# A layer of attention and experts on eight cores: opening stage written out, and five late loads moved

## The chip, the cores and the metric

The kernel runs on the 8 cores of one Trainium2 chip. Each core takes one of the eight sequences of the batch, 2048 rows by 2048 columns, with all weights, and no core waits for another. The metric is the device time in microseconds (us) of the slowest core, median of several runs.

## What is computed

```python
# per core: x is [2048, 2048] f32; 16 heads of 128; 8 experts of rank 64
def layer(x):
    n = layernorm(x)
    q, k, v = n @ W_Q[h].T, n @ W_K[h].T, n @ W_V[h].T          # for each head h
    pattern = softmax(where(causal, -1e9, q @ k.T / sqrt(128)))
    x = x + sum_h (pattern @ v) @ W_O[h].T
    m = layernorm(x)
    p = softmax(m @ Wr.T + br)                                  # 8 experts
    e, w = argmax(p), max(p)
    return x + w * ((m @ A[e].T) @ B[e].T) / 64
```

## The kernel before, in words

Rows are worked in 16 tiles of 128. The five engines and the DMA queues run one hand-written program each, tied by semaphores: an engine does its instructions in the order of its block and waits where a count is not yet reached. There is no scheduler, so that order is the schedule.

**Opening stage (0 to 107 us).** For each row tile t: SP asks for x (`x_load`, L1005, 1 MB a tile, six buffers `xst`); DVE takes statistics (`ln_stats`, four BN_STATS and one BN_AGGR); POOL makes the scale and shift (`ln_scale`, L842 to L846, three small operations); ACT applies them (`ln_apply`, L748, into one of four buffers `xnb`). Tiles 0 to 9 (`TURN` = 10) are then transposed by PE (L504, 16 matmuls against the identity into a `sc` bank) and copied to `xnT` by DVE (`xT_evac`, L573). Tiles 10 to 15 are transposed by DMA from SP (`x_turn`, L1089), one after the other and behind all of SP's x loads. PE meanwhile computes V of the first pair of heads for each tile (`v_unit`, L383, 16 matmuls of 256 columns) and K and Q of head 0 for four tiles at a time (`qk_unit`, L394, 16 matmuls of 512 columns), both into the two `acc` banks, which ACT empties (L753, L761, L763). All orders are loops over t: PE does transposition t, then V of t-2, then for odd t from 5 one K or Q unit. The weights come over POOL's queue with a cast to bf16: V's (`wvp`) once half of x tile 0 is there and ahead of `ln_scale(0)`, K's and Q's (`load_first`, L870) behind `ln_scale(4)`.

**Attention (107 to 1017 us).** `order_of` gives each head's order of tiles; a tile's step is scores (L414), row maximum on DVE, exp on ACT (L781), normalization on DVE (L628), a DMA transposition of the probabilities from SP (`p_turn`, L1014, pT<-pbig or pT<-psmall) and, by the table `PVS`, P times V (`pv`, L431). Between them PE does the next head's K, Q and V. Weights and constants come over POOL's queue, z (the heads' outputs) goes to DRAM and comes back as `zin`.

**End of attention.** In heads 14 and 15 SP issues, behind the transposition of each step, one piece of a late load (`late_loads`): residual tile 0, the expert weights `faT`, z pair 0, residual tiles 1 and 2 (`xt_load`, four pieces of 256 KB each), z pair 1 (`load_z`, four pieces), the rest of `faT`. POOL, once step 12 of head 15 has its first exp, issues all of residual tile 3, does `g_scale(0)`, issues residual tile 4, does `g_scale(1)`, issues z pair 2, waits for the first DMA transposition of the second layer norm (`g_T[0]`), and issues residual tile 5 (L908 and L897). The names xt0 to xt5 count tiles in the order of the last stage. PE ends with out_proj(2, 0), pv(126), out_proj(2, 1), pv(127), out_proj(2, 2), out_proj(2, 3). pv(127) needs the transposed probabilities of tile 15, the last transposition.

**Last stage (to the end).** For each tile PE does the output projection (`out_proj`, L456, four chunks of 16 matmuls), the experts' first product (L468, L472) of a tile three back, and the second (L493); DVE adds to `xt`, POOL stores. `out_proj(4, 0)` is the first to need z pair 2.

## Time and profile before

| | |
|---|---|
| median of 3 runs | 1329.36 us (1324.63, 1329.36, 1333.21) |
| the profiled execution, its own time | 1330.86 us |
| its span (slowest core, core 2) | 1329.3 us; the other cores 1313.7 to 1328.5 |
| busy, share of the span | PE 96%, PEld 57%, DVE 60%, ACT 43%, POOL 19% |

PE is TensorE's matmul, PEld its weight load (beside the matmul), DVE VectorE, ACT ScalarE, POOL GpSimd, SP SyncE, which here only issues DMAs; SPq and POOLq are those engines' own issuing. A row of the timeline has start, duration, engine, line, operation, output<-inputs, shape and count, and in brackets the idle time of the engine just before and what ended it. The chain of waits is followed back from the last instruction: each piece is what the next one had to wait for. The granted clock of TensorE is given as a share of 2.4 GHz: 1.00 is that, 0.50 is 1.2 GHz.

### The profile page before, as it was taken

To read this page: it belongs to the slowest core of one execution; us is meant where nothing else is said; L and a number is where in the kernel's file an instruction comes from. 1 tells how busy PE (TensorE), PEld (TensorE's weight loads), DVE (VectorE), ACT (ScalarE), POOL (GpSimd) and SP (SyncE) were. 2 spreads that over 40 slices of the span, in tenths; PEclk is the share of its full clock that TensorE was granted. 3 is DMA by queue.
4 is the path that set the end of the run, shared out by engine and by line. 5 is a ranking of instruction groups with operands and counts; after the bars stand their busy time and mean duration, and the time that the engine had idled before them with its cause. 6 is when DMAs were issued, how large, how long until landed. Compare 5 with 4: busy or idle time off the path is not lost.

```text
span 1329.3 us, 26100 instructions; the slowest of 8 cores (1313.7 to 1329.3 us)
## 1 busy us (share of the span) xinstructions
PE 1269.8 (96%) x7936; PEld 758.4 (57%) x7936; DVE 801.9 (60%) x2014; ACT 574.1 (43%) x1218; POOL 252.2 (19%) x522
## 2 busy tenths in 40 slices
PE   2899999999999999999999999999995999999998
PEld 2655666666666666656666665556552555555555
DVE  4735666666666666666666667676682455454446
ACT  3544555555555555555555555565531101011010
POOL 1221212121121211112121100100011132323212
PEclk9899999999999999999999999999998999999999
DMA  8996999999999999999999968975997654645435
GB/s 248 298 167 84 136 134 134 131 139 132 138 137 135 136 128 144 136 127 135 140 133 137 141 97 127 142 127 118 179 184 153 147 155 130 170 138 160 128 92 178
DMA packets 408486, 192.65 MB, mean 145 GB/s; under 512 B 342016, under 2 KB 391936, under 8 KB 406304
## 3 DMA queue, kind: packets, MB, share of 16 engines
q1 hardware_dynamic: 358400, 117.92, 49.4%
q0 software_dynamic: 49952, 73.07, 36.1%
q8 instruction: 69, 1.13, 0.4%
q14 instruction: 65, 0.53, 0.2%
HBM read 121.21 MB, written 28.87 MB: 113 GB/s over the span
## 4 chain that ended last, share of the span: by engine, by line
PE 85%; DMA 6%; DVE 3%; ACT 2%; SPq 2%; issue 2%; DVEq 0%; POOL 0%; ACTq 0%; POOLq 0%
PE acc L394 29%; PE acc L383 15%; PE sc L456 14%; PE acc L431 8%; PE sc L414 8%; DMA pT<-pbig 3%; PE sc L468 2%; PE sc L472 2%; PE acc L493 2%; PE sc L493 2%; DMA xst<-x 2%; PE acc L456 2%; ACT pbig L781 1%; SPq L1014 1%; DMA wqk<-wk 1%
## 5 line engine op out<-in xcount | busy, mean ns | idle before, releaser
L394 PE MATMUL acc<-xnT,wqk 128*128 128x512 bf16 x2048 | 464.4, 380 | 3.0 <-DMA wqk<-wk 3.0
L394 PEld LDWEIGHTS acc<-xnT,wqk 128*128 128x128 bf16 x2048 | 199.2, 98 | 229.3 <-issue 5.9
L781 ACT ACTIVATE pbig<-sc,nmx 128x1024 bf16<-128x1024 f32 (+7 forms) x256 | 234.7, 923 | 72.5 <-DVE nmx L612 46.4
L383 PE MATMUL acc<-wvp,xnT 128*128 128x256 bf16 x2048 | 247.0, 275 | 3.6 <-DMA xnT<-xnb 3.2
L383 PEld LDWEIGHTS acc<-wvp,xnT 128*128 128x128 bf16 x2048 | 199.2, 98 | 56.7 <-issue 15.1
L599 DVE TENSOR_REDUCE negm<-sc 128x1 f32<-128x896 f32 (+5 forms) x196 | 134.8, 688 | 151.7 <-PE sc L414 151.1
L456 PE MATMUL sc<-woT,zin 128*128 128x512 bf16 x840 | 191.3, 380 | 3.4 <-DMA zin<-zd 3.4
L414 PE MATMUL sc<-kT,qT 128*128 128x512 bf16 (+3 forms) x640 | 159.3, 347 | 4.2 <-ACT pbig L781 3.1
L431 PE MATMUL acc<-pT,vs 128*128 128x256 bf16 x1024 | 134.2, 275 | 13.9 <-DMA pT<-pbig 12.2
L753 ACT ACTIVATE vs<-acc 128x256 bf16<-128x256 f32 x128 | 48.9, 382 | 211.5 <-PE acc L383 211.3
L456 PEld LDWEIGHTS sc<-woT,zin 128*128 128x128 bf16 x840 | 82.3, 98 | 99.7 <-issue 4.7
L610 DVE TENSOR_REDUCE negm<-sc 128x1 f32<-128x1024 f32 x112 | 136.7, 1221 | 0.6
L431 PEld LDWEIGHTS acc<-pT,vs 128*128 128x128 bf16 x1024 | 99.2, 98 | 44.6 <-issue 23.2
L635 DVE TENSOR_TENSOR xt<-sc,xt 128x512 f32<-128x512 f32 x56 | 38.7, 692 | 137.6 <-PE sc L456 137.6
L781 ACT ACTIVATE psmall<-sc,nmx 128x256 bf16<-128x256 f32 (+7 forms) x128 | 94.8, 741 | 48.0 <-DVE nmx L603 34.0
L794 ACT ACTIVATE expl<-lg,lmn 128x8 f32<-128x8 f32 x16 | 4.8, 300 | 255.6 <-DVE lmn L656 255.6
L628 DVE TENSOR_SCALAR pbig<-pbig,rinv 128x1280 bf16<-128x1280 bf16 (+7 forms) x128 | 81.5, 636 | 14.3 <-DVE rinv L623 0.9
L414 PEld LDWEIGHTS sc<-kT,qT 128*128 128x128 bf16 x640 | 56.7, 98 | 39.6 <-issue 8.4
L865 POOL DMA_DIRECT2D wqk<-wq x60 | 31.7, 530 | 211.6 <-ACT pbig L781 138.2
L865 POOL DMA_DIRECT2D wqk<-wk x56 | 29.9, 535 | 181.0 <-ACT pbig L781 155.5
L908 POOL DMA_DIRECT2D xt<-x x52 | 28.0, 546 | 167.2 <-ACT psmall L781 104.1
L621 DVE TENSOR_TENSOR ssum<-sums 128x1 f32<-128x1 f32 x128 | 20.2, 158 | 63.7 <-ACT pbig L781 63.2
(89 smaller groups left out, 1242.2 us busy)
## 6 DMA issues: line engine op xcount, KB each, us to landing
xst<-x SPq DMA_DIRECT2D x15, 1024.0 KB, 17.3
out<-xt POOLq DMA_DIRECT2D x60, 256.0 KB, 3.0
xt<-x POOLq DMA_DIRECT2D x52, 256.0 KB, 4.2
woT<-wo POOLq DMA_DIRECT2D x64, 128.0 KB, 6.4
wqk<-wq POOLq DMA_DIRECT2D x60, 128.0 KB, 4.9
zd<-zs SPq DMA_DIRECT2D x120, 64.0 KB, 4.4
wvp<-wv POOLq DMA_DIRECT2D x56, 128.0 KB, 4.9
wqk<-wk POOLq DMA_DIRECT2D x56, 128.0 KB, 5.0
```

The lines of the kernel that those rows point to most:

```text
L383: mm = pe.matmul(acc[b][:, 0:256], xnT[:, j, dc, c:c+128], wvp[pair % 2][:, dc, :], start=(dc == 0), stop=(dc == DC-1))
L394: mm = pe.matmul(acc[b][:, 0:512], wqk[:, n % 3, dc, :], xnT[:, j, dc, :], start=(dc == 0), stop=(dc == DC-1))
L414: mm = pe.matmul(sc[n % 3][:, o:o+k1-k0], qT[h % 2][:, tile*128:(tile+1)*128], kT[h % 2][:, k0:k1], start=True, stop=(k1 < keys or h not i ...
L431: pe.matmul(acc[b][:, 0:256], vs[(h // 2) % 2][:, blk, e0:e0+128], blocks[:, blk, :], start=(blk == 0), stop=False)
L456: mm = pe.matmul(o_bank(i, dmc), z, woT[:, h, dmc*512:(dmc+1)*512], start=(h == 0), stop=(h == NH-1))
L493: mm = pe.matmul(y_bank[dmc], hmT[:, i % 2, q, :], fbB[:, q, dmc*512:(dmc+1)*512], start=(q == 0), stop=(q == 3))
L599: then_own(dve.tensor_reduce(negm[:, r, 0:1], sc[n % 3][:, 0:o], axis=AX.X, op=ALU.min))
L610: then_own(dve.tensor_reduce(negm[:, r, 2:3], sc[n % 3][:, 0:1024], axis=AX.X, op=ALU.min))
L628: dve.tensor_scalar(rows, rows, rinv[:, q:q+1], None, op0=ALU.mult).then_inc(s_nrm, 1)
L753: act.activation(vs[pair % 2][:, tile, :], acc[bank_of[("v", pair, tile)]][:, 0:256], AF.Copy).then_inc(v_ev, 1)
L781: act.activation(p_rows(seq)[:, beg:end], sc[n % 3][:, 0:end-beg], AF.Exp, bias=nmx[:, seq % 4:seq % 4 + 1], scale=-1.0, accum_out=sums[:, ...
L865: pool.dma_start(out=wqk[:, n % 3, 4*q:4*q+4].rearrange("p c e -> p (c e)"), in_=src[n // 2, :, 512*q:512*q+512]).then_inc(wqk_ld[n % 3], 16)
```

## The change

Two edits.

**The opening stage** is a list instead of loops. Fourteen tiles are transposed by PE and copied by DVE; only tiles 12 and 13 (`TURNED`) by DMA. K and Q of head 0 come in ten units (`QK_FIRST`): the first four of 256 columns, so that the first needs tiles 0 and 1 only. x tile 0 is loaded in two halves and not four quarters, and its layer norm is applied in four pieces, each releasing four of PE's transpositions. POOL does `ln_scale(0)` ahead of V's weights, and asks for K's and Q's behind `ln_scale(2)` and its constants. V of tile 15 is last on PE, behind the last K and Q.

**The late loads.** On SP z pair 1 and residual tile 2 change places. On POOL residual tile 3 goes out one piece at a time at steps 7, 9, 11 and 13 of head 15; z pair 2 and residual tile 4 go behind the wait for `g_T[0]`, with residual tile 5.

```diff
+QK_FIRST = ((0, 0, 256), (1, 0, 256), (0, 256, 512), (1, 256, 512), (0, 512, 1024), (1, 512, 1024),
+            (0, 1024, 1536), (1, 1024, 1536), (0, 1536, 2048), (1, 1536, 2048))
+TURNED = (12, 13)
-TURN = 10
...
@@ PE
+            def turn(i):
+                if i:
+                    pe.wait_ge(ln_app, i)
+                if xT_rank(i) >= 3:
+                    pe.wait_ge(xT_ev, xT_rank(i) - 2)
+                for dc in range(DC):
+                    if i == 0 and dc % 4 == 0:
+                        pe.wait_ge(ln_app0, dc // 4 + 1)
+                    mm = pe.transpose(sc[xT_rank(i) % 3][:, 64*dc:64*dc+64].bitcast(BF16),
+                                      xnb[:, i % 4, dc*128:(dc+1)*128], idb[:])
+                mm.then_inc(xT_mm, 1)
+
+            def qk_first(i):
+                mat, beg, end = QK_FIRST[i]
+                for tile in range(beg // 128, end // 128):
+                    turned(tile)
+                qk_unit(0, i)
+
+            turn(0)
+            turn(1)
+            v_first(0)
+            turn(2)
+            turn(3)
+            qk_first(0)
...
@@ DVE
-            for t in range(NT + 2):
-                if t < NT:
-                    ln_stats(t)
-                if 2 <= t < TURN + 2:
-                    xT_evac(t - 2)
+            ln_stats(0)
+            xT_evac(0)
+            ln_stats(1)
+            ln_stats(2)
+            ln_stats(3)
+            xT_evac(1)
+            ln_stats(4)
+            xT_evac(2)
+            xT_evac(3)
+            ln_stats(5)
+            xT_evac(4)
+            ln_stats(6)
...
@@ POOL
-            pool.wait_ge(x_q[2], 16)
-            pool.dma_start(out=wvp[0][:].rearrange("p c e -> p (c e)"), in_=wv_d[0]).then_inc(wv_ld[0], 16)
...
             ln_scale(0)
+            load_v0()
             ln_scale(1)
+            pool.wait_ge(x_q[1], 16)
             ln_scale(2)
-            ln_scale(3)
-            for t in range(4, NT):
+            constants()
+            load_first(0)
+            load_first(1)
+            for t in range(3, 13):
                 ln_scale(t)
...
-            at_step(15, 12)
             for q in range(4):
+                at_step(15, 7 + 2 * q)
                 xt_load(3, q)
             g_scale(0)
+            g_scale(1)
+            pool.wait_ge(g_T[0], 16)
+            for q in range(4):
+                load_z(2, q)
             for q in range(4):
                 xt_load(4, q)
-            g_scale(1)
-            for q in range(4):
-                load_z(2, q)
-            pool.wait_ge(g_T[0], 16)
             for q in range(4):
                 xt_load(5, q)
...
@@ SP
                 elif 21 <= n < 25:
-                    xt_load(2, n - 21)
+                    load_z(1, n - 21)
                 elif 25 <= n < 29:
-                    load_z(1, n - 25)
+                    xt_load(2, n - 25)
...
-            for t in range(TURN, NT):
-                x_turn(t)
+            x_turn(12)
+            x_turn(13)
```

The order on PE at the start of the program, before; `sc<-idb,xnb` is a transposition, `acc<-wvp_51,xnT` a V unit, `acc<-xnT,wqk` a K or Q unit:

```order
L504 MATMUL sc<-idb,xnb 128x128 x48
L383 MATMUL acc<-wvp_51,xnT 128x256 x16
L504 MATMUL sc<-idb,xnb 128x128 x16
L383 MATMUL acc<-wvp_51,xnT 128x256 x16
L504 MATMUL sc<-idb,xnb 128x128 x16
L383 MATMUL acc<-wvp_51,xnT 128x256 x16
L504 MATMUL sc<-idb,xnb 128x128 x16
L383 MATMUL acc<-wvp_51,xnT 128x256 x16
L394 MATMUL acc<-xnT,wqk 128x512 x16
```

and of the change:

```order
L526 MATMUL sc<-idb,xnb 128x128 x32
L402 MATMUL acc<-wvp_51,xnT 128x256 x16
L526 MATMUL sc<-idb,xnb 128x128 x32
L413 MATMUL acc<-xnT,wqk 128x256 x16
L402 MATMUL acc<-wvp_51,xnT 128x256 x32
L526 MATMUL sc<-idb,xnb 128x128 x16
L413 MATMUL acc<-xnT,wqk 128x256 x16
L402 MATMUL acc<-wvp_51,xnT 128x256 x16
L413 MATMUL acc<-xnT,wqk 128x256 x16
L526 MATMUL sc<-idb,xnb 128x128 x16
```

The first K unit stood behind six transpositions and four V units, and now stands behind four transpositions and one V unit; the transposition of tile 4 stands behind it.

The order on POOL at the end of attention, before; `xt3` to `xt5` are residual tiles 3 to 5, `zin` is z pair 2:

```order
L908 DMA xt3_72<-x 128x512 [waits s_exp,qk_mm,v_mm]
L908 DMA xt3_72<-x 128x512 x3
L854 TENSOR_TENSOR vare_85<-mv_81,epsv_83 128x1 [waits g_aggr]
...
L908 DMA xt4_73<-x 128x512 [waits v_mm]
L908 DMA xt4_73<-x 128x512 x3
L854 TENSOR_TENSOR vare_85<-mv_81,epsv_83 128x1 [waits g_aggr]
...
L897 DMA zin_44<-zd 128x1024 [waits zs_st0,zs_st1,zs_st2,zs_st3,o_mm]
...
L908 DMA xt5_74<-x 128x512 [waits g_T0,pT_big0,pT_big1,pT_big2]
```

and of the change:

```order
L1043 DMA xt3_72<-x 128x512 [waits s_exp,qk_mm,v_mm]
L1043 DMA xt3_72<-x 128x512 [waits s_exp] x3
L989 TENSOR_TENSOR vare_85<-mv_81,epsv_83 128x1 [waits g_aggr]
...
L989 TENSOR_TENSOR vare_85<-mv_81,epsv_83 128x1 [waits g_aggr]
...
L1032 DMA zin_44<-zd 128x1024 [waits g_T0,zs_st0,zs_st1,zs_st2,zs_st3,o_mm]
...
L1043 DMA xt4_73<-x 128x512 [waits v_mm]
L1043 DMA xt4_73<-x 128x512 x3
L1043 DMA xt5_74<-x 128x512 [waits pT_big0,pT_big1,pT_big2]
```

xt4 and zin stood ahead of the wait for `g_T0` and now stand behind it; nothing else on POOL moved there.

The order on SP over the last steps of attention, before; a row with pT is a step's transposition, with 128 times its number of key blocks:

```order
L1014 DMA_TRANSPOSE pT0_67<-psmall_66 128x4x128
L1033 DMA zin_44<-zd 128x1024
L1014 DMA_TRANSPOSE pT0_67<-pbig_65 128x14x128
L1033 DMA zin_44<-zd 128x1024
L1014 DMA_TRANSPOSE pT1_68<-psmall_66 128x2x128
L1033 DMA zin_44<-zd 128x768
L1014 DMA_TRANSPOSE pT1_68<-pbig_65 128x15x128
L1039 DMA faT_45<-fab 128x1040
L1014 DMA_TRANSPOSE pT1_68<-psmall_66 128x1x128
L1039 DMA faT_45<-fab 128x1040
L1014 DMA_TRANSPOSE pT1_68<-pbig_65 128x16x128
L1039 DMA faT_45<-fab 128x1040 x3
```

and of the change:

```order
L1156 DMA_TRANSPOSE pT0_67<-psmall_66 128x4x128
L1201 DMA xt2_71<-x 128x512
L1156 DMA_TRANSPOSE pT0_67<-pbig_65 128x14x128
L1201 DMA xt2_71<-x 128x512
L1156 DMA_TRANSPOSE pT1_68<-psmall_66 128x2x128
L1201 DMA xt2_71<-x 128x512
L1156 DMA_TRANSPOSE pT1_68<-pbig_65 128x15x128
L1181 DMA faT_45<-fab 128x1040
L1156 DMA_TRANSPOSE pT1_68<-psmall_66 128x1x128
L1181 DMA faT_45<-fab 128x1040
L1156 DMA_TRANSPOSE pT1_68<-pbig_65 128x16x128
L1181 DMA faT_45<-fab 128x1040 x3
```

Between the same transpositions stands a residual piece where a z piece stood; z pair 1 went out four steps earlier. The `faT` pieces did not move.

## Rows read from the trace of the kernel before

**Rows 1.** Span and mean granted clock of two of the eight cores.
```profile
core 1: 1313.7 us, clock 0.997
core 2: 1329.3 us, clock 0.991
```

**Rows 2.** Waits, 0 to 110 us, core 2: us in total, times, longest.
```profile
PE sc L504 <- ACT xnb L748: 26.3, 7, 15.3
```

**Rows 3.** Window, length, busy us: PE, PEld, DVE, ACT, POOL; clock, DMA share, GB/s.
```profile
0.00:110.00 110.00, 76.48 (x565) 52.69 (x566) 56.00 (x94) 43.98 (x42) 26.54 (x82) 0.95 0.89 220
```

**Rows 4.** Timeline of the opening, core 2: start, us, engine, line, operation.
```profile
13.07 2.09 ACT L748 ACTIVATE xnb<-xst,nmr,rstd 128x2048 bf16<-128x2048 f32 x1 [9.73 <-POOL nmr L846]
...
29.88 2.46 DVE L565 BATCH_NORM_STATS2 bst<-xst 128x6 f32<-128x512 f32 x4
...
40.46 1.16 DVE L573 COPY xnT<-sc 128x2048 bf16<-128x2048 bf16 x1
...
46.53 5.30 PE L394 MATMUL acc<-xnT,wqk 128*128 128x512 bf16 x16 [2.97 <-DMA wqk<-wk]
...
107.37 1.02 PE L414 MATMUL sc<-kT,qT 128*128 128x512 bf16 x4 [1.05 <-ACT qT L761]
```

**Rows 5.** Chain of waits, 0 to 108 us, core 2: start, us, what.
```profile
34.83 11.56 DMA wqk<-wk
...
54.76 1.05 PE sc L504 x16
...
57.56 3.47 PE acc L394 x16
...
70.19 3.49 PE acc L383 x32
```

**Rows 6.** DMA issues, 0 to 110 us: count, KB each, median us to landing.
```profile
wqk<-wk POOLq DMA_DIRECT2D x2, 512.0 KB, 10.0
...
wqk<-wq POOLq DMA_DIRECT2D x1, 512.0 KB, 17.2
...
xnT<-xnb SPq DMA_TRANSPOSE x6, 6.6
```

**Rows 7.** Waits of PE, 940 us to the end, core 2.
```profile
PE acc L431 <- DMA pT<-pbig: 11.2, 2, 9.9
PE sc L456 <- DMA zin<-zd: 3.4, 1, 3.4
```

**Rows 8.** Timeline of the end of attention, core 2.
```profile
989.09 2.23 POOL L908 DMA_DIRECT2D xt<-x  x4 [0.22 <-issue]
...
992.44 7.42 SPq L1014 DMA_TRANSPOSE pT<-pbig  x1
...
998.52 0.75 DVE L628 TENSOR_SCALAR pbig<-pbig,rinv 128x2048 bf16<-128x2048 bf16 x1
...
1002.52 4.83 SPq L1014 DMA_TRANSPOSE pT<-pbig  x1
...
1017.87 3.36 PE L431 MATMUL acc<-pT,vs 128*128 128x256 bf16 x15 [9.91 <-DMA pT<-pbig]
...
1025.48 3.40 PE L456 MATMUL sc<-woT,zin 128*128 128x512 bf16 x15
...
1028.65 2.12 POOL L908 DMA_DIRECT2D xt<-x  x4 [24.27 <-issue]
```

**Rows 9.** Timeline of PE, the same place on core 1.
```profile
1005.17 1.80 PE L431 MATMUL acc<-pT,vs 128*128 128x256 bf16 x15 [1.66 <-DMA pT<-pbig]
```

**Rows 10.** DMA issues, 940 to 985 us, core 2.
```profile
pT<-pbig SPq DMA_TRANSPOSE x7, 4.6
```

**Rows 11.** DMA, 1000 to 1020 us, core 2: totals, a queue's share, an issue.
```profile
DMA packets 4721, 3.27 MB, mean 163 GB/s; under 512 B 3838, under 2 KB 3838, under 8 KB 4718
...
q0 software_dynamic: 304, 0.98, 29.7%
...
zin<-zd POOLq DMA_DIRECT2D x1, 192.0 KB, 13.7
```

More of the change, by code:

```diff
@@ L81, in v_need, with xT_rank, turn_count @@
     return 16 * pair + 1 + max(v_index(pair, tile) for tile in range(last + 1))
+def xT_rank(t):
+    return sum(i not in TURNED for i in range(t))
+def turn_count(t):
+    return sum(i % 4 == t % 4 for i in TURNED if i <= t)
 def chunks_of(tile):
@@ L153, in take @@
         banks[key] = len(banks) % 2
-    for t in range(NT + 2):
-        if t >= 2:
-            take(("v", 0, t - 2))
-        if 5 <= t < NT and t % 2:
-            take(("qk", 0, (t - 5) // 2))
-    take(("qk", 0, 6))
-    take(("qk", 0, 7))
+    for kind, i in FIRST_UNITS:
+        take((kind, 0, i))
     for seq in range(256):
@@ L200, in build_program @@
         ln_nm = sem("ln_nm")
+        ln_app0 = sem("ln_app0")
+        xT_tr = [sem(f"xT_tr{i}") for i in range(4)]
         ln_app = sem("ln_app")
@@ L203, in build_program @@
         xT_ev = sem("xT_ev")
-        xT_tr = [sem(f"xT_tr{i}") for i in range(4)]
         wqk_ld = [sem(f"wqk_ld{i}") for i in range(3)]
@@ new lines, in _ @@
+            turn(1)
[3 more added lines that the diff above has]
+            qk_first(0)
+            v_first(1)
+            v_first(2)
+            turn(4)
+            qk_first(1)
+            v_first(3)
+            qk_first(2)
+            turn(5)
+            v_first(4)
+            qk_first(3)
+            turn(6)
+            v_first(5)
+            turn(7)
+            v_first(6)
+            turn(8)
+            v_first(7)
+            qk_first(4)
+            turn(9)
@@ L517, in _ @@
+            qk_first(5)
+            v_first(8)
+            turn(10)
+            turn(11)
+            v_first(9)
+            v_first(10)
+            v_first(11)
+            qk_first(6)
+            v_first(12)
+            qk_first(7)
+            turn(14)
+            v_first(13)
+            turn(15)
+            v_first(14)
+            qk_first(8)
+            qk_first(9)
+            v_first(15)
             for seq in range(256):
@@ L797, in _ @@
             act.activation(idw[:], idb[:, 0:1], AF.Identity)
-            for t in range(NT + 3):
-                if t < NT:
-                    ln_apply(t)
-                if t >= 3:
-                    v_evac(0, t - 3)
-                if 6 <= t <= NT and t % 2 == 0:
-                    qk_evac(0, (t - 6) // 2)
+            ln_apply(0)
+            ln_apply(1)
+            ln_apply(2)
+            ln_apply(3)
+            v_evac(0, 0)
+            ln_apply(4)
+            qk_evac(0, 0)
+            v_evac(0, 1)
+            v_evac(0, 2)
+            qk_evac(0, 1)
+            ln_apply(5)
+            qk_evac(0, 2)
+            v_evac(0, 3)
+            ln_apply(6)
+            qk_evac(0, 3)
+            v_evac(0, 4)
+            ln_apply(7)
+            v_evac(0, 5)
+            ln_apply(8)
+            v_evac(0, 6)
+            v_evac(0, 7)
+            ln_apply(9)
+            qk_evac(0, 4)
+            ln_apply(10)
+            ln_apply(11)
+            v_evac(0, 8)
+            qk_evac(0, 5)
+            ln_apply(12)
+            v_evac(0, 9)
+            v_evac(0, 10)
+            ln_apply(13)
+            v_evac(0, 11)
             qk_evac(0, 6)
+            ln_apply(14)
+            v_evac(0, 12)
+            ln_apply(15)
             qk_evac(0, 7)
+            v_evac(0, 13)
+            v_evac(0, 14)
+            qk_evac(0, 8)
+            qk_evac(0, 9)
+            v_evac(0, 15)
             for seq in range(256):
@@ L918, in at_step, with load_v0, constants @@
                 pool.wait_ge(s_exp, chunk_id(16 * h + k, 0) + 1)
+            def load_v0():
+                pool.dma_start(out=wvp[0][:].rearrange("p c e -> p (c e)"), in_=wv_d[0]).then_inc(wv_ld[0], 16)
+            def constants():
+                for e in range(NE):
+                    pool.memset(desc[:, e:e+1], float(NE - e))
+                pool.memset(maskU[:], 0.0).then_inc(c_mask, 1)
+                pool.wait_ge(c_mask, 1)
+                pool.affine_select(maskU[:], maskU[:], [[-1, 128]], ALU.is_ge, MASKED,
+                                   base=0, channel_multiplier=1).then_inc(c_mask, 1)
             pool.memset(epsv[:], EPS)
```

138 lines of the change are left out of this document (79 added, 59 removed).

## The prediction

> **What bounds the kernel now.** I read the cores first. The slowest, core 2, spans 1329.3 us and core 1, with the same program, 1313.7 [rows 1]: something in this program costs one core 16 us and another nothing, and the time is that of the unlucky core. Then PE's waits, since PE is busy 96% of the span. They stand in two places only. In the opening stage PE is busy 76.48 of 110 us [rows 3]; it waits 26.3 us for the layer norm of single tiles, 15.3 of them before the first [rows 2], and 2.97 for K's weights [rows 4]. At the end of attention it waits 3.4 us for z pair 1 and 9.9 us for the transposed probabilities of tile 15 [rows 7]. The timeline shows what that second wait is: the rows of tile 15 are normalized by 998.52 + 0.75 = 999.3, but SP is held by the issue of the transposition before (7.42 us from 992.44), issues the last one at 1002.52, and PE gets it at 1017.87 [rows 8]. On core 1 the same wait is 1.66 us [rows 9]. Behind the long wait TensorE runs at half clock, 3.36 us for the 15 matmuls that take 1.80 on core 1 [rows 8, 9]. Between the two places PE has no wait worth naming, so I cost the 900 us between them at nothing: the order there doesn't change, and the `acc` banks alternate as before (26 units in the opening, and not 24).
>
> **The opening, part by part.** Before, the first K unit begins at 46.53, held by K's weights: issued at 34.83, landed 11.56 us later [rows 5]. From there the stage is PE's, and attention starts at 107.37 [rows 4].
>
> *When the weights are asked for.* Before, the issue comes 34.83 - 29.88 = 4.95 us after the statistics of tile 4 begin [rows 4, 5]. Now it is behind those of tile 2. Tile 0: ACT starts at 13.07 as before and its 2.09 us are cut in four, so that PE's 16 transpositions run beside them and end near 15.5; but DVE now copies tile 0 (1.16 us [rows 4]) ahead of the statistics of tile 1, so tile 1 is done near 19.5. That is a loss for tile 1 of some 3 us, and it delays nothing that PE needs before K's weights. Statistics of tile 2 start at 19.5, plus 4.95, plus 1.1 for the constants that now stand ahead (an estimate, ten short operations): K's weights are issued at 25.5, 9 us sooner. V's weights go out some 3 us later than before, ahead of them in the same queue.
>
> *When they land.* Below, the median of the two K transfers is 10.0 [rows 6], so the second took 8.4; above, Q's weights, issued with K's, took 17.2 [rows 6]. I take K's own 11.56 [rows 5], since the queues are as full as they were (share 0.89 of the DMA engines over the stage [rows 3]): 37.1.
>
> *What PE does from there.* V of tile 0 and the transpositions of tiles 0 to 3 are done some 3 us before. After 2.97 us of idling the first K unit took 5.30 and not 3.47 us [rows 4, 5], and I charge the same 1.7 again. Units from the chain: a transposition 1.05, a K or Q unit 3.47, two V units 3.49, so one 1.745, and half a K or Q unit, of the same shape, the same [rows 5]. K half 1.75 + two V 3.49 + transposition of tile 4 1.05 + 1.7 for the clock: 45.2. From here PE's list is 9 transpositions (9.45), 13 V and 3 half units (16 x 1.745 = 27.9) and 6 full units (20.8): 58.2, to 103.4. Cover: DVE still has 10 x 2.75 + 10 x 1.16 = 39 us, to 84, some 8 us ahead of PE's last transposition; ACT is busy 44 of 110 us [rows 3]. If that cover is gone, each tile costs PE up to 1 us. The four further transpositions (4.2 us of PE, 4.6 of DVE) are in these sums; they replace DMA transpositions of 6.6 us each, one after the other [rows 6]. Two stay, and tile 12's is asked for near 77 and needed near 84: 0.5 for that. Attention starts at 103.9. V of tile 15 stands behind the last Q unit, so the 1.05 us wait for Q's eviction [rows 4] is covered. **Gain 3.5 us**, between -2.2 (weights after 17.2) and 7.
>
> **The end of attention, part by part.** z pair 1 goes out four steps sooner, so its 3.4 us wait goes; residual tile 2, late by as much, is used by DVE only after out_proj(2, 0), and four pieces have 10 us. Residual tile 3 in pieces is not needed before 1025. With z there in time PE is ready for pv(127) at 1017.87 - 9.91 - 3.4 = 1004.6. So the 3.4 us are worth nothing unless the transposition is sooner too: that is what is late next.
>
> *When tile 15 lands.* Around it POOL had eight residual pieces and z pair 2 in flight: the second four residual pieces are issued at 989.09 [rows 8], and in 1000 to 1020 POOL's packets take 29.7% of the engines [rows 11]. All but one residual piece are gone from there. SP's own packets stay: tiles 14, 0 and 15, residual tile 2 where z was, and the `faT` pieces. I expect SP's long issue to shrink so that the last one goes out as soon as the rows are normalized, at 999.4. Bounds for its landing: 4.6, the median of the pT<-pbig just before [rows 10], and 15.2, as now (1002.52 to 1017.87, less a tenth for the semaphore [rows 8]). I take 7.6: nearer to the lower row, as nothing of POOL's is left, but this is the largest of all and two `faT` pieces are ahead. It lands at 1007.0. pv(127) then takes 1.85 at full clock [rows 9], out_proj(2, 2) 3.47 [rows 5]: out_proj(2, 3) begins at 1012.5, where now it begins at 1025.48 [rows 8]. **Gain 13.0 us**, between 3 (landing 15.2 after 999.4) and 15.4 (PE never waits).
>
> *What is queued behind.* POOL's wait for g_T[0] now holds z pair 2 and residual tiles 4 and 5, and then g_scale(2). Before, POOL got there at 1028.65, 7.5 us after pv(127) [rows 8]; now near 1016.5. out_proj(4, 0) needs z pair 2 after six chunks and one experts_in (as many matmuls as two V units, 3.5, and 0.6 for the turn), 6 x 3.47 + 4.1 = 24.9 us behind pv(127), at 1033.9: 17.4 us for a transfer that took 13.7 [rows 11]. Covered, cost nothing; the price without cover is below.
>
> **Sum.** 1330.86 (the profiled execution) - 3.5 - 13.0 = 1314.4. That execution lies 1.5 above the median of the runs, so 1313 for the median. A check from the other side: core 1, with hardly any of the waits at the end, spans 1313.7; less 3.5 and with the 1.5 us around the span that is 1312, and the slowest of eight lies a little above.
>
> **The rivals.**
>
> *Only POOL's share comes back.* Taking POOL's packets away gives back 29.7% and no more: the landing becomes 15.2 x 0.703 = 10.7, at 1010.1, 3.1 later than I say: 1316. The Trainium skill, DMA: Bandwidth & Descriptors, section Issuing engines are not separate DMA queues, says that DMAs of all issuing engines run on the same 16 engines and interleave; by that rule this is what moving POOL's loads can give, and rows 11 have the share. Against it: the issue of tile 14, 7.42 us, and the landing of tile 15 are both far above the row of just before, when SP's queue alone was in use.
>
> *SP's own queue makes the wait.* Tile 14, three residual pieces and `faT` keep SP's issue at 1002.52, and the landing is 10.7 from there: 1013.2, an idle PE for 9 us, and the half clock again (3.36 for 1.80, and 0.8 in the next chunk): 1313 + 6.2 + 2.4 = 1322. For it: 4.83 us for the last issue itself [rows 8]. Against it: core 1 waits 1.66 with the same queue.
>
> *The weights are no sooner.* K's weights take 17.2 like Q's, as three weight transfers and x share the engines: first K unit at 42.7, and since DVE's copy of tile 4 is behind PE's unit everything moves with it, 5.6 us: 1319.
>
> *Slower: the burst behind g_T[0].* z pair 2, residual tiles 4 and 5, 2 MB of the experts' second weights and two transpositions, 5.9 MB, are all asked for within some 10 us. It decides once z pair 2 takes over 17.4 us from its issue. At the 163 GB/s of 1000 to 1020 us [rows 11] the burst is 36 us long; if z came last in it, out_proj(4, 0) would stand 19 us: 1332, slower than before, and 1352 if z pair 3, behind it in the same queue, pays again. For it: 13.7 is close to 17.4. Against it: z is first in its queue and under 1 MB.
>
> **How the numbers follow.** Forecast (1309 to 1317) 0.47; POOL's share, 1316, 0.16; SP's own queue, 1322, 0.15; weights no sooner, 1319, 0.11; the burst 0.05, of which 0.03 is paid twice; better than forecast (K's weights and the transposition both 3 us sooner, 1307) 0.06. A measurement of this kernel tells about 1% from no change, that is 1316.1 and 1342.7. Faster by over 1%: 0.42 of the forecast, half of the share rival and the better case, 0.56; slower by over 1%: 0.03; within 1% the rest, 0.41. The range, 1306 to 1325, leaves out the burst and the outer ends.
>
> **What would show it right or wrong.** First K unit of 256 columns at 37 (right from 34 to 40), attention from 104, PE without a wait of over 1 us between 46 and 103. At the end: no wait for zin; the last DMA_TRANSPOSE of pT issued before 1001 - 3.5 and landed within 10 us; pv(127) at full clock; no wait of PE for zin or of DVE for xt near out_proj(4, 0). The spread of the cores' spans, now 15.6 us, shrinks to some 5. The prediction is wrong if the slowest core still waits over 5 us for pT<-pbig, if the first K unit comes after 42, or if a new wait stands in the last stage.

## The result, and the profile after

| | before | after |
|---|---|---|
| median | 1326.99 us, 4 runs (1324.12 to 1333.21) | 1312.33 us, 4 runs (1308.79 to 1319.52) |
| the profiled execution | 1330.86 us, slowest core 1329.3 | 1319.52 us, slowest core 1317.8 |
| attention starts, median of the 8 cores (range) | 107.3 (107.1 to 110.2) | 102.7 (101.5 to 104.4) |
| pv(127) starts after that, the worst core | 910.5 | 898.3 |

The ratio of the times is 0.9892, with an interval of 0.985 to 0.9933: 1.1% faster. In what follows, an execution in which the cores of one die show a lower granted clock and take over 1% longer counts in a kernel's median, but not in its ratio, its core median or its spread. The profiled execution is the slowest of the four of after, 7.2 us over their median. The cores of after, those that matter below:

```profile
core 0: 1304.9 us, clock 0.997
...
core 2: 1309.0 us, clock 0.997
core 3: 1317.8 us, clock 0.994
...
core 6: 1312.3 us, clock 0.997
```

They still lie 12.9 us apart (15.6 before), where core 3 is the slow one and the next, core 6, is 5.5 us ahead. So there are two questions: what the change gained on every core, and what core 3 has that the others have not. I read core 3 as core 2 of before was read. The opening first: PE's waits, then the stage's window.

```profile
PE sc L526 <- ACT xnb L845: 13.7, 1, 13.7
PE sc L526 <- ACT xnb L848: 7.9, 1, 7.9
PE acc L413 <- DMA wqk<-wk: 3.6, 1, 3.6
```

```profile
0.00:110.00 110.00, 82.21 (x675) 60.82 (x676) 62.40 (x102) 47.57 (x51) 26.54 (x82) 0.97 0.77 201
```

PE is busy 82.21 of 110 us where it was 76.48 [rows 3]; part of that is attention's work, which now begins inside the window. It waits 13.7 us for the first tile and 7.9 for the second, 21.6 against 26.3 [rows 2], and 3.6 for K's weights, 2.97 before [rows 4]. The timeline has where these stand:

```profile
16.49 1.23 DVE L642 COPY xnT<-sc 128x2048 bf16<-128x2048 bf16 x1 [5.36 <-PE sc L526]
17.63 2.46 DVE L634 BATCH_NORM_STATS2 bst<-xst 128x6 f32<-128x512 f32 x4
...
24.29 1.86 PE L526 MATMUL sc<-idb,xnb 128*128 128x128 bf16 x16 [7.90 <-ACT xnb L848]
...
26.02 0.62 POOL L1005 DMA_DIRECT2D wqk<-wk  x1 [0.17 <-issue]
...
38.02 3.57 PE L413 MATMUL acc<-xnT,wqk 128*128 128x256 bf16 x16 [3.64 <-DMA wqk<-wk]
...
41.39 4.77 PE L402 MATMUL acc<-wvp,xnT 128*128 128x256 bf16 x32
...
45.99 1.06 PE L526 MATMUL sc<-idb,xnb 128*128 128x128 bf16 x16
...
104.42 1.03 PE L434 MATMUL sc<-kT,qT 128*128 128x512 bf16 x4
```

The rows tell the whole opening. DVE's copy of tile 0 (16.49) stands ahead of the statistics of tile 1 (17.63), which had been waiting behind it; PE then idles 7.90 us for tile 1 (24.29). POOL asks for K's weights at 26.02, 8.8 us sooner than at 34.83 [rows 5], and they land in time for 38.02, 8.5 us sooner than 46.53 [rows 4]. That first K unit takes 3.57 us for 16 matmuls of 256 columns, which take 1.91 at full clock: it begins after 3.64 us of idling, and the two V units behind it still take 4.77, where [rows 5] has 3.49 for two. From 45.99 PE has no wait left, and attention starts at 104.42, where it was 107.37 [rows 4].

The end of attention and the last stage, PE's waits from 940 us on:

```profile
PE sc L476 <- DMA zin<-zd: 5.1, 1, 5.1
PE acc L451 <- DMA pT<-pbig: 2.5, 2, 1.4
```

```profile
995.14 2.30 SPq L1156 DMA_TRANSPOSE pT<-pbig  x1
...
1001.37 1.80 PE L451 MATMUL acc<-pT,vs 128*128 128x256 bf16 x15 [1.43 <-DMA pT<-pbig]
...
1006.51 3.40 PE L476 MATMUL sc<-woT,zin 128*128 128x512 bf16 x15
...
1010.41 2.21 POOL L1032 DMA_DIRECT2D zin<-zd  x4 [12.96 <-PE sc L476]
...
1032.82 5.42 PE L476 MATMUL sc<-woT,zin 128*128 128x512 bf16 x15 [5.11 <-DMA zin<-zd]
```

The wait for the transposed probabilities of tile 15 is gone but for 1.43 us (9.91 before [rows 8]). SP issues the last transposition at 995.14 and not at 1002.52, in 2.30 us and not 4.83, and pv(127) starts 6.2 us later at full clock, 1.80 us against 3.36. The first `zin` chunk of out_proj(2, 3) begins at 1006.51, where it was 1025.48: 19.0 us sooner, 3.0 of them from the opening. But 7.1 of the 19 are given back at once. PE stands 5.11 us at 1032.82, in out_proj(4, 0), for z pair 2, which POOL asked for at 1010.41, and the clock is down behind that wait: 5.42 us for 15 matmuls that take 3.40 at 1006.51, 2.0 more. The transfer itself, `zin` of POOL between 1000 and 1015 us:

```profile
L1032 POOL DMA_DIRECT2D zin<-zd x4: 536/537/622, 1010.4 to 1012.1; - x4
...
  PE sc L476: 5.1, 1
...
DMA to landing us min/median/max: 8.9/14.3/20.5
```

The four go out from 1010.4 to 1012.1; if the last of them is the one that takes 20.5, it lands at 1032.6, just ahead of PE's 1032.82. On core 6 the same wait is 2.8 us, on the other six there is none; their pieces took at most 7.1 to 13.0 us. All of core 3, from 107.37 and 1330.86 of before: opening 3.0, up to out_proj(2, 3) 16.0 more, new wait and its clock -7.1, together 11.9, where the executions differ by 11.3.

### The profile page after: what moved, and what is told of

It reads as the page before. It is cut to its first block, busy times and chain, and to the rows that moved or that the text cites. A ratio compares the mean times of both kernels' runs of the same rounds, so it can differ in the third digit from the quotient of the medians.

```text
span 1317.8 us, 26345 instructions; the slowest of 8 cores (1304.9 to 1317.8 us)
## 1 busy us (share of the span) xinstructions
PE 1271.4 (96%) x8032; PEld 764.6 (58%) x8032; DVE 806.8 (61%) x2018; ACT 575.7 (44%) x1223; POOL 252.1 (19%) x522
## 4 chain that ended last, share of the span: by engine, by line
PE 86%; DMA 5%; DVE 4%; issue 2%; ACT 2%; POOL 0%; SPq 0%; DVEq 0%; ACTq 0%; POOLq 0%
PE acc L413 31%; PE acc L402 16%; PE sc L476 13%; PE acc L451 8%; PE sc L434 8%; PE acc L513 2%; PE sc L513 2%; PE sc L488 2%; PE sc L492 2%; ACT pbig L881 2%; DMA pT<-pbig 2%; DMA zin<-zd 2%; DMA wqk<-wk 1%; PE sc L526 1%; DMA pT<-psmall 1%
## 5 line engine op out<-in xcount | busy, mean ns | idle before, releaser
L413 PE MATMUL acc<-xnT,wqk 128*128 128x512 bf16 (+1 forms) x2080 | 464.8, 377 | 3.7 <-DMA wqk<-wk 3.6
L413 PEld LDWEIGHTS acc<-xnT,wqk 128*128 128x128 bf16 x2080 | 202.4, 98 | 227.2 <-issue 5.0
L697 DVE TENSOR_SCALAR pbig<-pbig,rinv 128x1280 bf16<-128x1280 bf16 (+7 forms) x128 | 81.5, 637 | 14.2 <-DVE rinv L692 0.8
L861 ACT ACTIVATE qT<-acc 128x512 bf16<-128x512 f32 (+1 forms) x65 | 38.3, 590 | 43.5 <-PE acc L413 43.4
```

The source lines that it names most:

```text
L413: mm = pe.matmul(acc[b][:, 0:end-beg], wqk[:, n % 3, dc, :], xnT[:, beg // 512, dc, beg % 512:beg % 512 + end - beg], start=(dc == 0), sto ...
L697: dve.tensor_scalar(rows, rows, rinv[:, q:q+1], None, op0=ALU.mult).then_inc(s_nrm, 1)
```

## The experiments

**What was open.** Theory 1: POOL's burst of loads (z pair 2, residual tiles 3 and 4) around 990 us held SP's issue and the last transposition, and taking it away is the gain at the end. Its rival: the exchange on SP, z pair 1 four steps sooner, is what gains. Theory 2: in the opening, the gain is that K's weights are asked for sooner. Its rival: it is that PE and not DMA transposes tiles 10, 11, 14 and 15, so that nothing waits for the DMA any more. Theory 3: the new wait, for z pair 2, is the price of the burst behind `g_T[0]`. Its rival: chance in one core of one execution. An expectation tells its theories in its own words, and where it letters them, by its own letters.

Two numbers beside the median of the slowest core help here, since that one hangs on the unluckiest of eight. Both are over the runs that count for the ratio: the *core median* (the median span of all cores) and the *spread* (slowest less fastest core, median of the runs). Up to four kernels were measured in a group, on one chip, with their own runs of before; each group had another chip, so kernels are best compared within a group.

| kernel | median us (runs) | ratio to before, interval | core median | spread |
|---|---|---|---|---|
| before, group 1 | 1333.72 (19) | | 1319.4 | 15.6 |
| open_alone | 1318.1 (4) | 0.9873, 0.9809 to 0.9938 | 1309.8 | 10.9 |
| late_alone | 1322.09 (10) | 0.9914, 0.9871 to 0.9956 | 1314.8 | 7.8 |
| pool_alone | 1320.75 (4) | 0.9889, 0.982 to 0.9959 | 1315.7 | 7.4 |
| swap_alone | 1331.85 (10) | 1.0006, 0.9974 to 1.0038 | 1320.5 | 16.0 |
| before, group 2 | 1335.85 (19) | | 1320.5 | 20.1 |
| change_again | 1319.37 (5) | 0.9897, 0.985 to 0.9944 | 1309.5 | 10.3 |
| z_sooner | 1310.8 (4) | 0.9848, 0.9803 to 0.9894 | 1307.0 | 5.0 |
| w_late | 1324.34 (10) | 0.9938, 0.991 to 0.9967 | 1316.2 | 9.6 |
| turn_all | 1325.7 (10) | 0.9946, 0.9922 to 0.997 | 1319.0 | 8.9 |
| before, group 3 | 1331.87 (13) | | 1320.9 | 15.7 |
| both | 1310.08 (4) | 0.9839, 0.9779 to 0.9898 | 1303.5 | 8.2 |
| fb_spread | 1316.87 (5) | 0.9875, 0.9814 to 0.9935 | 1307.2 | 8.0 |
| copy_later | 1311.81 (4) | 0.9854, 0.9798 to 0.9911 | 1302.9 | 9.0 |
| z_sooner_2 | 1313.54 (10) | 0.9868, 0.9836 to 0.9901 | 1307.9 | 6.2 |

### The two parts, each alone: open_alone, late_alone

open_alone is the changed kernel with POOL's and SP's late loads as before:

```diff
-            for q in range(4):
-                at_step(15, 7 + 2 * q)
-                xt_load(3, q)
-            g_scale(0)
-            g_scale(1)
-            pool.wait_ge(g_T[0], 16)
-            for q in range(4):
-                load_z(2, q)
-            for q in range(4):
-                xt_load(4, q)
+            at_step(15, 12)
+            for q in range(4):
+                xt_load(3, q)
+            g_scale(0)
+            for q in range(4):
+                xt_load(4, q)
+            g_scale(1)
+            for q in range(4):
+                load_z(2, q)
+            pool.wait_ge(g_T[0], 16)
...
-                    load_z(1, n - 21)
+                    xt_load(2, n - 21)
...
-                    xt_load(2, n - 25)
+                    load_z(1, n - 25)
```

> The opening of the change with the late loads as before. My theory (the two edits work on different waits and add up): attention starts near 103 to 104.5 us on every core, 3 to 4 us sooner than before, and the waits at the end of attention are those of before, up to 10 us for pT on one or two cores; 3.5 us faster than before, about 1323. Rival (the long wait at the end hangs on how the opening leaves the queues): the wait for pT goes or halves, and the time is under 1318.

Measured: 1318.1, and 9.6 us off the core median. Attention starts at 101.5 to 105.1 on the eight cores (median 103.8). At the end the longest single wait for pT is 3.9 us, and that for `zin` 2.6. So the opening carries more than its 3.5 us, and the end became shorter with the old late loads too. That is what the rival had said (the wait for pT goes or halves), and the time is at its border of 1318.

late_alone is before with the new late loads (the diff above turned round, on before):

> The late loads of the change with the opening as before. My theory: attention starts at 107.4 as before; the wait for zin at out_proj(2, 0) is gone and the slowest core waits under 3 us for pT; 11 to 13 us faster than before, about 1315, with a new wait of 2 to 6 us for z pair 2 in the last stage on one or two cores. Rival (most of what the change gained is the opening's): under 6 us faster, over 1321.

Measured: 1322.09, 11.6 us faster as expected; core median 4.6 us less and the spread halved, 15.6 to 7.8. Waits for pT<-pbig are 3.0 at most in total, attention starts at 108.2 (median), and one core has the new wait, 3.9 us for z pair 2. The two parts alone sum to 14.2 us of core median, and the whole change has 11.0 in the next group: as far as two groups can be compared, they overlap.

### POOL or SP: pool_alone, swap_alone

pool_alone has the diff's POOL part alone on before, swap_alone SP's part alone:

```diff
# swap_alone, on before
                 elif 21 <= n < 25:
-                    xt_load(2, n - 21)
+                    load_z(1, n - 21)
                 elif 25 <= n < 29:
-                    load_z(1, n - 25)
+                    xt_load(2, n - 25)
```

> Only POOL's part of the late loads (residual tile 3 in pieces, z pair 2 and residual tile 4 behind the second layer norm's first transposition); SP's order and the opening as before. My theory (POOL's burst stood in front of tile 15's transposition): the pT wait of the slowest core falls from 10 to under 3 us although z pair 1 is still last on SP, the wait for zin at out_proj(2, 0) stays at up to 3 us; 9 to 12 us faster than before, about 1317. Rival (SP's own queue makes the wait): pT waits stay at 4 to 10 us on several cores, under 4 us faster.

> Only SP's exchange of z pair 1 and residual tile 2. My theory (without POOL's part the z wait only moves into the pT wait behind it): the wait for zin is gone, the one for pT is longer by as much, up to 10 to 13 us on the slowest core; within 2 us of before. Rival (SP's own order decides when tile 15 lands): the pT wait falls under 5 us and the kernel is over 6 us faster.

Measured: pool_alone 0.9889, swap_alone 1.0006 with its interval from 0.9974 to 1.0038. The waits of PE from 940 us on, swap_alone's slowest core and then the worst core of pool_alone:

```profile
PE acc L431 <- DMA pT<-psmall: 7.7, 1, 7.7
PE acc L431 <- DMA pT<-pbig: 6.4, 3, 4.3
```

```profile
PE acc L431 <- DMA pT<-pbig: 2.6, 2, 1.5
```

14.1 us of waiting against 2.6, and in pool_alone no core waits for `zin` of pair 1 either, although z pair 1 goes out as late as before. What POOL's packets do to SP is in the issue of the last but one pT<-pbig, core 7 of swap_alone and of pool_alone:

```profile
995.94 7.32 SPq L1014 DMA_TRANSPOSE pT<-pbig  x1
```

```profile
991.52 2.31 SPq L1014 DMA_TRANSPOSE pT<-pbig  x1
```

SP is held 7.32 us by the issue of that transposition where POOL has asked for eight pieces just before, and 2.31 where it has asked for one. Over all cores it is 4.6 to 7.4 us in before, 4.5 to 7.9 in swap_alone, 2.1 to 2.5 in pool_alone, and 1.6 to 4.0 in after. Theory 1 stands, and its rival falls: the exchange on SP is worth nothing by itself. Nor does it add to POOL's part: pool_alone, without it, has 0.9889, and late_alone, with it, 0.9914.

The burst is not all that can hold this issue, though. In the run named both (below), where POOL asks for single pieces as in after, it is 1.6 to 6.2 us, and over 5 on three cores; core 3:

```profile
983.90 6.24 SPq L1158 DMA_TRANSPOSE pT<-pbig  x1
```

What holds it there was not followed.

### The opening: w_late, turn_all

change_again is the changed kernel once more, measured beside the others of its group.

> The changed kernel once more, on the same chip as the next three. All theories: attention starts at 102 to 105 us, PE waits under 3 us for pT at the end of attention, z pair 2 is waited for on one or two cores in the last stage; 14 to 18 us faster than before.

Measured: 0.9897, as the first time (0.9892). The wait for z pair 2 is there again, on four cores, 1.5, 4.4, 3.6 and 3.5 us. The longest single wait for pT is 3.9 us, over the 3 expected. The median time, 1319.37, is 7.0 above the first time, and so is that of before, by 8.9: times of two groups are not to be set side by side, only their ratios.

w_late is the new opening with K's and Q's weights asked for where they were, behind `ln_scale(4)`; turn_all is before with `TURN` = 16, so that PE transposes every tile:

```diff
# w_late, on the changed kernel
             constants()
-            load_first(0)
-            load_first(1)
             for t in range(3, 13):
                 ln_scale(t)
+                if t == 4:
+                    load_first(0)
+                    load_first(1)
# turn_all, on before
-TURN = 10
+TURN = 16
```

> The change, with K's and Q's first weights asked for behind ln_scale(4), as before. My theory (from the first K unit on the opening is a full list of PE's work): issue near 33, first K unit near 44.5 instead of 37.5, attention starts 6 to 8 us later, near 110, and the kernel loses 6 to 8 us against the change. Rival (the opening is bound by the layer norm's chain or by x, and PE would catch up): under 3 us lost.

> The kernel before with one number changed: all 16 tiles are transposed by PE and copied by DVE, none by DMA. Theory A (a good part of the opening's gain is the DMA transpositions of tiles 14 and 15, whose two waits of 2 to 4 us in a row also halve TensorE's clock): no wait for xnT, full clock from 85 us on, the first K unit as before at 47; six more transpositions cost PE 6 us beside it, so attention starts at 104 to 107 on every core, none at 110 or more, and the kernel is 1 to 5 us faster than before. Theory B (my prediction's: the DMA transpositions cost nothing that their replacement does not cost too, and only the earlier weights count): attention starts at 107 to 109 and the time is within 1 us.

w_late, core 5, timeline:

```profile
35.08 0.64 POOL L1005 DMA_DIRECT2D wqk<-wk  x1 [0.52 <-issue]
...
46.91 3.36 PE L413 MATMUL acc<-xnT,wqk 128*128 128x256 bf16 x15 [10.86 <-DMA wqk<-wk]
```

PE stands 10.86 us for K's weights, and attention starts at 111.4 (median of the cores, 110.0 to 113.3), 8.0 us later than in change_again. In the time that is 5.0 us, in the core median 6.7. Against late_alone, which has the old opening with the same late loads, w_late gains nothing (4.3 us of core median below its before, late_alone 4.6): the rest of the rewritten opening, its pieces and its fourteen transpositions by PE, is worth nothing without the sooner weights. Its attention even starts 3.2 us later than late_alone's 108.2, since the new order leaves more of PE's work behind the first K unit (66.3 us from there to attention against 60.3, medians). What makes up for it comes later: from the start of attention to pv(127) it is 894.1 us in w_late and 897.4 in late_alone, with the same late loads. Why that stretch is shorter was not followed. turn_all, core 7:

```profile
47.83 4.43 PE L394 MATMUL acc<-xnT,wqk 128*128 128x512 bf16 x10 [3.56 <-DMA wqk<-wk]
...
103.27 7.07 PE L394 MATMUL acc<-xnT,wqk 128*128 128x512 bf16 x32
111.44 1.02 PE L414 MATMUL sc<-kT,qT 128*128 128x512 bf16 x4 [1.09 <-ACT qT L761]
```

No unit waits for a DMA transposition any more, K's weights are still waited for (3.56), and attention starts at 110.2 (median, 107.9 to 111.4), later than either theory had it: not sooner than in before, since the six further transpositions are 6 us of PE in a stage that is PE's from the first K unit on. Theory 2 stands, its rival falls as the cause of an earlier start. turn_all is nevertheless 0.5% faster, some 7 us, more than either theory allowed, with less than half the spread (8.9 to 20.1); that comes behind the opening, where its longest single wait for pT is 3.5 us.

### The new wait: z_sooner, fb_spread, z_sooner_2

z_sooner asks for z pair 2 as soon as the last transposition of probabilities has landed, ahead of the wait for `g_T[0]`; fb_spread leaves z where it is and spreads the eight pieces of the experts' second weights over twice the distance:

```diff
# z_sooner, on the changed kernel
             g_scale(1)
-            pool.wait_ge(g_T[0], 16)
+            for r in range(3):
+                pool.wait_ge(pT_big[r], 16 * len(range(r, 128, 3)))
             for q in range(4):
                 load_z(2, q)
+            pool.wait_ge(g_T[0], 16)
# fb_spread, on the changed kernel
-                if t < 2:
+                if t % 2 == 0 and t < 4:
                     for q in range(4):
-                        load_fb(4 * t + q)
+                        load_fb(2 * t + q)
```

> The change, with z pair 2 asked for as soon as the last transpositions of the probabilities have landed, some 9 us ahead of g_T[0]; residual tiles 4 and 5 stay behind g_T[0]. My theory (z pair 2 is late because it is asked for in one burst with the experts' weights and two transpositions): it lands by 1020, PE has no wait for zin in the last stage on any core, waits for pT do not grow; the slowest core is 2 to 7 us shorter than that of the unmodified change where that one waits, the median 1 to 4 us lower. Rival (it is the load of the DMA engines over the whole stretch, not the time of asking): the wait for zin stays at 2 to 5 us on some core, or the transposition g_T is late in its place and PE waits for it.

> The change, with the second half of the experts' second weights (1 MB, four pieces) behind the third transposition g_T and not the second, some 11 us later, out of the burst; z pair 2 still behind g_T[0]. Theory of the time of asking: z pair 2 still lands 9 to 20 us after its issue at the slowest, the wait for zin stays on some core, at 1 to 5 us. Theory of the burst's size: without that 1 MB z pair 2 lands within 12 us, and no core waits for zin in the last stage; 1 to 4 us faster than the change.

Measured: z_sooner 1310.8, 8.6 us below change_again beside it; no core waits for z, and the spread is 5.0 us, half. fb_spread has no such wait either. The landing of z pair 2, in z_sooner on core 3 (975 to 1015 us) and then in fb_spread on core 5, its worst (1000 to 1018 us):

```profile
DMA to landing us min/median/max: 4.0/4.4/5.1
```

```profile
DMA to landing us min/median/max: 9.9/10.0/10.8
```

5.1 and 10.8 us at most where core 3 of after had 20.5. Either edit removes the wait, one by leaving the burst and one by thinning it. In the four profiles of kernels so edited (both and z_sooner_2, below, among them) no core of 32 waits; in the six with the whole burst behind `g_T[0]` 11 of 48 do (after 2, change_again 4, late_alone 1, w_late 2, copy_later 2, pool_alone none). Theory 3 stands; which core is hit changes from one execution to the next. A second run of z_sooner on another chip:

> z pair 2 sooner once more, on the same chip as the others of this batch. All theories: attention from 102 to 105, no wait for zin on any core, pT waits under 3 us, 18 to 22 us faster than before.

It gave 1313.54 (0.9868): again no wait for z in its profile, spread 6.2. So the wait is gone in the trace, but the gain over the change is between 0.3 and 0.5% in the ratio, which this measurement does not tell from none.

### Sooner still: both, copy_later

both is z_sooner with K's weights also ahead of `ln_scale(2)`; copy_later is the changed kernel with DVE's copy of tile 0 behind the statistics of tile 1:

```diff
# both, on z_sooner
             pool.wait_ge(x_q[1], 16)
+            load_first(0)
             ln_scale(2)
-            constants()
-            load_first(0)
             load_first(1)
+            constants()
# copy_later, on the changed kernel
             ln_stats(0)
-            xT_evac(0)
             ln_stats(1)
+            xT_evac(0)
             ln_stats(2)
```

> The change with z pair 2 sooner and, in the opening, K's weights asked for ahead of ln_scale(2) (some 4 us sooner), Q's behind it and the constants last. My theory (a microsecond by which K's weights land sooner is one by which attention starts sooner, until PE's own list ahead of the first K unit, done at 34 to 35, is the bound): first K unit at 34 to 36 and not 37 to 38, attention from 99 to 102, 2 to 3 us faster than with z pair 2 sooner alone. Rival (K's weights only take the engines from V's weights and x, so that V of tile 0 and the next transpositions are late by as much): first K unit at 37 or later, no gain or a loss.

> The change, with DVE's copy of tile 0 behind the statistics of tile 1 and not ahead. By my prediction's step (the copy makes tile 1 about 3 us later, but nothing that PE needs ahead of K's weights is delayed by it): PE's 7.9 us wait for tile 1 shrinks by 2 to 4 us, the first K unit stays at 37 to 38.5, or comes up to 1 us sooner since POOL asks for K's weights sooner by what DVE gains on tile 2, and the time is within 2 us of the change. Rival (the chain of tile 1 to tile 4 bounds the start): attention starts 3 us sooner.

copy_later, core 3, timeline:

```profile
12.13 2.70 PE L526 MATMUL sc<-idb,xnb 128*128 128x128 bf16 x16 [12.13 <-ACT xnb L845]
...
18.90 1.86 PE L526 MATMUL sc<-idb,xnb 128*128 128x128 bf16 x16 [4.06 <-ACT xnb L848]
...
21.54 0.62 POOL L1005 DMA_DIRECT2D wqk<-wk  x1 [0.17 <-issue]
...
26.80 3.57 PE L402 MATMUL acc<-wvp,xnT 128*128 128x256 bf16 x16 [6.04 <-DMA wvp<-wv]
...
33.87 1.91 PE L413 MATMUL acc<-xnT,wqk 128*128 128x256 bf16 x16 [0.80 <-DMA wqk<-wk]
```

Counted from PE's first transposition, which starts at 12.13 here and at 13.68 in after, POOL asks for K's weights after 9.4 us and not after 12.3, on every core. The wait for them is 0.80 us and no longer 3.64, and the K unit runs at full clock, 1.91 us and not 3.57; so it does on all eight cores, after waits of 0.7 to 1.8 us, where in after it is 2.8 to 3.6 us after 3.3 to 5.2. PE's wait for tile 1 falls from 7.90 to 4.06 us, but its next one, for V's weights, is 6.04. Attention starts at 99.2 (median, 98.2 to 100.9), 3.5 us sooner than in after, as the rival had it. fb_spread, in the same group, has the opening of after: its attention starts at 103.3, and its core median is 1307.2. Against it copy_later gains 4.1 us at the start of attention and 4.3 of core median. both comes to the same by the other way, weights 8.5 us after the first transposition, attention at 98.9 (97.7 to 99.8), somewhat sooner than the 99 to 102 expected:

```profile
20.79 0.62 POOL L1005 DMA_DIRECT2D wqk<-wk  x1 [0.24 <-issue]
...
33.56 1.91 PE L413 MATMUL acc<-xnT,wqk 128*128 128x256 bf16 x16
```

The time is 1311.81 for copy_later, which keeps the waits for z pair 2 (4.8 and 5.2 us on two cores), and 1310.08 for both, the lowest here; its core median is 4.4 below that of z_sooner_2, which has the same late loads. copy_later together with z_sooner was not run.

## Why the prediction was right, and where it was not

The time, 1312.33, is 0.7 us from the 1313 of the forecast. That closeness is partly luck: before came out at 1326.99, 2.4 below the 1329.36 that the forecast started from, so that it is 14.7 us of gain for 16.4; the changed kernel once more gave 1319.37; and two errors of the sum have opposite signs, the end's gain too small and the burst at nothing. Two steps failed outright: what the copy of tile 0 delays, and the cover of z pair 2.

**K's weights.** Issue forecast at 25.5, landing at 37.1; measured on core 3 26.02 and 38.02, and 11.86 us for the transfer, by the chain:

```profile
26.02 11.86 DMA wqk<-wk
```

The choice of 11.56 over 10.0 and 17.2 held. Against the forecast of 103.9 attention starts at 104.42 on this core and at 102.7 in the median. **The opening's 3.5 us were too few for most cores.** Between the two slowest cores it is 2.95, but 4.6 between the medians. The forecast took one core, on which attention started at 107.37; over the four profiles of the old opening the medians are 107.3, 108.2, 108.5 and 109.9, since some cores lose clock in it (last section), and over the six of the new one 102.7 to 103.8. The sooner weights alone, in the new order, are worth 8.0 (w_late). And open_alone's 9.6 us of core median say that more than the start of attention comes with the opening.

**"It delays nothing that PE needs before K's weights"**, of the copy of tile 0 ahead of the statistics of tile 1, is the first step that failed. The copy delays tile 1, through it the statistics of tile 2, and behind those stands the issue of K's weights; the sum even had their late start in it (19.5, measured 20.56), but not that 3 us of it could be had back. copy_later has them, with the clock of the K unit: 4.1 us against fb_spread, 3.5 against after.

**The end.** Forecast were an issue at 999.4 less the opening's gain, a landing 7.6 us later, a gain of 13.0. Issue at 995.14 and pv(127) 6.2 us behind it: a gain of 16.0 on the slowest core. The term was mis-sized by 3.0 us: 1.4 of them are the landing, 6.2 for the 7.6 taken, 1.3 the issue, which comes 890.7 us after the start of attention and not 892.0, and the rest is in the two units behind. The half clock is gone, as forecast. On no core of after is a single wait for pT longer than 3.1 us, and on none of change_again than 3.9. The reason given, POOL's packets, is shown by pool_alone against swap_alone. *SP's own queue* falls with the same pair. *Only POOL's share comes back* falls too. The Trainium skill, DMA: Bandwidth & Descriptors, section Issuing engines are not separate DMA queues, has DMAs of every issuer interleave on the same 16 engines; the trace agrees that they are not apart (SP's issue is 7.32 us with POOL's burst and 2.31 without), but here the loss was larger than the share of the packets. With 29.7% of the engines taken [rows 11], giving that back makes 15.2 us into 10.7, and the measured path from issue to PE is 6.2; and SP's issue of tile 14 falls from 7.42 us [rows 8] to between 1.6 and 4.0. z pair 1's wait went, as forecast, and either part alone removes it: swap_alone by the exchange, and pool_alone with z as late as before. *The weights are no sooner* falls by the 11.86 us above.

**"Covered, cost nothing"**, of z pair 2 behind `g_T[0]`, missed. The cover was right, 17.4 us forecast and 1010.41 to 1027.71, 17.3 us, there. The length was not: 13.7 us is what a piece took in the old traffic [rows 11], and it was put for a burst that the same text had at 5.9 MB within 10 us. In that burst the slowest piece took 20.5. What the rival *the burst behind g_T[0]* described came true in place and kind, with 5.1 us and 2.0 of clock in place of its 19, on two cores of eight in the profile and four in change_again. It is one of the three signs by which the text itself would call the prediction wrong, a new wait in the last stage; the other two did not show. So the profiled execution is 5.1 above the 1314.4 of the sum: 3.0 less by the end, 0.5 more by the opening, 7.1 by the burst, 0.5 unexplained. The spread, forecast at 5, was 12.9 in it, 2.8 to 7.6 in the three others, and 7.0 to 17.7 in change_again; z_sooner has the 5.

**The 900 us between**, costed at nothing, were nearly so: PE's waits from 104 to 940 us are 3.7 us on core 3 of after and 5.4 on core 3 of before, 1.1 of these ahead of attention. What makes w_late some 3 us shorter than late_alone up to pv(127) may lie in them in part; it was not followed.

**Open.** open_alone and turn_all wait at most 3.9 and 3.5 us for a pT, with the old late loads, and before waits 10.1. POOL's burst is there in both, and SP's issue is held by up to 7.3 us in open_alone. Why a different opening softens what comes 900 us later was not tried; no run here changes the phase of the steps against POOL's loads alone. What holds SP's issue in the run named both is open too.

## What to carry to other kernels

Loads in one queue can hold the issue of DMA transpositions in another (4.5 to 7.9 us here against 2.1 to 2.5): piece them, and ask for them when no late transposition is waited for. A transfer that is moved behind an event lands among all that this event releases, so cost it by a burst of that size and not by its old landing time. And where eight cores run one program, read all of them: the slowest tells which wait decides, the median core tells what an edit is worth.

## What the runs showed of the hardware

**A wait of some 3 us can take the clock, and does not always.** In the old opening V of tiles 14 and 15 waits for DMA transpositions. pool_alone, core 5, and then late_alone, core 0, PE's timeline:

```profile
96.82 2.48 PE L383 MATMUL acc<-wvp,xnT 128*128 128x256 bf16 x16 [3.28 <-DMA xnT<-xnb]
100.48 3.57 PE L383 MATMUL acc<-wvp,xnT 128*128 128x256 bf16 x16 [1.19 <-DMA xnT<-xnb]
103.85 7.55 PE L394 MATMUL acc<-xnT,wqk 128*128 128x512 bf16 x32
112.46 1.02 PE L414 MATMUL sc<-kT,qT 128*128 128x512 bf16 x4 [1.05 <-ACT qT L761]
```

```profile
95.00:100.00 5.00, 2.48 (x16) 1.71 (x16) 0.00 (x0) 0.38 (x1) 0.00 (x0) 0.80 1.16 162
100.00:105.00 5.00, 4.52 (x20) 2.80 (x21) 0.00 (x0) 0.38 (x1) 0.00 (x0) 0.52 0.00 0
```

```profile
93.24 1.91 PE L383 MATMUL acc<-wvp,xnT 128*128 128x256 bf16 x16 [1.85 <-DMA xnT<-xnb]
96.75 1.91 PE L383 MATMUL acc<-wvp,xnT 128*128 128x256 bf16 x16 [1.61 <-DMA xnT<-xnb]
98.50 7.07 PE L394 MATMUL acc<-xnT,wqk 128*128 128x512 bf16 x32
106.62 1.02 PE L414 MATMUL sc<-kT,qT 128*128 128x512 bf16 x4 [1.05 <-ACT qT L761]
```

With waits of 3.28 and 1.19 us the granted clock is 0.80 and then 0.52, near the lower of its two levels (1.2 GHz), and the second V unit takes 3.57; with 1.85 and 1.61 both take 1.91. From the first of these V units to attention it is 15.64 us on the one core and 13.38 on the other, 2.3 more although the wait inside is 0.4 shorter: 2.7 us between these two cores is this clock. 3.64 us ahead of the first K unit of after did the same, 0.80 in copy_later did not. But the length of the wait does not settle it. The same K unit in z_sooner, core 1, keeps the full clock behind 3.68 us:

```profile
38.02 1.91 PE L413 MATMUL acc<-xnT,wqk 128*128 128x256 bf16 x16 [3.68 <-DMA wqk<-wk]
```

**A DMA transposition in a burst.** In after, core 3, the three transpositions of the second layer norm are issued among z pair 2, the residual tiles and the experts' weights (1000 to 1040 us):

```profile
gT<-gb SPq DMA_TRANSPOSE x3, 21.2
```

```profile
1025.90 14.61 SPq L1227 DMA_TRANSPOSE gT<-gb  x1
```

21.2 us to land is the median of the three, and one issue holds SP 14.61 us. On the other cores of after the median is 3.9 to 20.5. In fb_spread it is 3.8 on core 3 between 1000 and 1033 us, and 3.7 to 8.4 on all eight up to 1040; the longest landing on core 3 is 9.4 there, and the longest issue 4.5.
